# Two layers on one core: the products without use at the start of layer 1 are taken out

**Profiler page.** How to read it: one execution, slowest core, us unless ns; L and a number is a source line. 1 busy time by engine, 2 the same in 40 slices (tenths; PEclk the granted TensorE clock), 3 DMA queues, 4 the chain that set the end, 5 groups by cost and what they waited for, 6 DMA issues and landing times.

```text
span 649.0 us, 14600 instructions
## 1 busy us (share of the span) xinstructions
PE 589.8 (91%) x3767; PEld 479.8 (74%) x3768; DVE 435.4 (67%) x1567; ACT 396.3 (61%) x947; POOL 260.2 (40%) x528
## 2 busy tenths in 40 slices
PE   4599999999753999999887999999999999999995
PEld 3488888888643999999644677777777777777763
DVE  4899999999343554455346777777777777776741
ACT  3489888889622444444213776676676776666661
POOL 2224777875654221121144444333443444432210
PEclk9699999999775999999899999999999999999999
DMA  5082122212116777777100000000000000000000
GB/s 158 25 263 66 49 78 69 73 51 64 40 43 202 240 239 236 231 232 230 30 16 10 8 10 12 13 16 16 16 13 12 16 16 12 14 16 10 10 9 16
DMA packets 39170, 46.72 MB, mean 72 GB/s; under 512 B 5152, under 2 KB 30816, under 8 KB 39136
## 3 DMA queue, kind: packets, MB, share of 16 engines
q1 hardware_dynamic: 35232, 39.24, 19.6%
q0 software_dynamic: 3328, 6.82, 3.9%
q10 hardware_dynamic: 576, 0.26, 0.1%
HBM read 34.58 MB, written 7.80 MB: 65 GB/s over the span
## 4 chain that ended last, share of the span: by engine, by line
PE 45%; DVE 2%; ACT 1%; POOL 1%; issue 1%; DMA 0%; POOLq 0%; DVEq 0%; ACTq 0%
PE banks L1654 10%; PE banks L1606 9%; PE banks L1700 4%; PE banks L1595 4%; PE banks L1708 4%; PE banks L1586 3%; PE banks L1688 2%; PE banks L1563 2%; PE banks L1640 2%; PE banks L1620 1%; PE banks L1677 1%; PE banks L1628 1%; PE banks L1576 1%; DMA y_got<-sorted_y,y_idx 0%; PE banks L1670 0%
## 5 line engine op out<-in xcount | busy, mean ns | idle before, releaser
L490 ACT ACTIVATE gate<-banks,b_cols 128x128 f32<-128x128 f32 x156 | 44.6, 368 | 57.6 <-PE banks L463 57.6
L463 PE MATMUL banks<-xg_cols,w 128*128 128x128 f32 x624 | 77.7, 279 | 0.3 <-ACT xg_cols L497 0.3
L463 PEld LDWEIGHTS banks<-xg_cols,w 128*128 128x128 f32 x624 | 74.4, 195 | 0.6 <-issue 0.6
L522 DVE SCALAR_TENSOR_TENSOR hidden<-banks,b_cols,gate 128x128 f32<-128x128 f32 x156 | 44.0, 344 | 43.9 <-ACT gate L490 34.8
L1654 PE MATMUL banks<-ffn_w,act_cols 128*128 128x128 f32 x512 | 70.0, 282 | 1.4 <-ACT act_cols L1779 1.4
L1654 PEld LDWEIGHTS banks<-ffn_w,act_cols 128*128 128x128 f32 x512 | 61.9, 191 | 6.3 <-ACT act_cols L1779 5.3
L1606 PE MATMUL banks<-slots_cols,ffn_w 128*128 128x512 f32 x128 | 60.4, 595 | 0.8 <-ACT slots_cols L1833 0.8
L548 POOL DMA_DIRECT2D xg<-sorted_x x40 | 21.9, 546 | 79.7 <-PE banks L472 62.3
L1779 ACT ACTIVATE act_cols<-banks 128x512 f32<-128x512 f32 x64 | 38.2, 599 | 19.0 <-PE banks L1606 18.8
L1930 POOL TENSOR_TENSOR var_eps<-mean_var_a,eps 128x2 f32<-128x2 f32 x16 | 3.7, 233 | 108.1 <-DVE mean_var_a L1973 108.1
L453 PE MATMUL banks<-w,hidden 128*128 x312 | 41.3, 275 | 0.5 <-DVE hidden L522 0.5
(11 more groups left out here) (246 smaller groups left out, 1556.1 us busy)
## 6 DMA issues: line engine op xcount, KB each, us to landing
w<-w_dram SPq DMA_DIRECT2D x39, 512.0 KB, 4.5
xg<-sorted_x POOLq DMA_DIRECT2D x40, 64.0 KB, 3.9
sorted_y<-y_rows SPq DMA_DIRECT2D x39, 64.0 KB, 3.6
x_in_rows<-x_dram SPq DMA_DIRECT2D x16, 128.0 KB, 2.2
x_res<-x_dram SPq DMA_DIRECT2D x16, 128.0 KB, 2.1
xa<-normed SPq DMA_DIRECT2D x16, 128.0 KB, 2.0
out_dram<-final SPq DMA_DIRECT2D x16, 128.0 KB, 1.8
stage<-normed SPq DMA_DIRECT2D x14, 128.0 KB, 2.1
```

Of the source, the lines that this page charges most:

```text
L463: last = pe.matmul(bank(u, k, c * P, (c + 1) * P), w1[parity][u][:, lo:lo + P], xg_cols[u][:, :], start=True, stop=True)
L490: act.activation(gate[u][:, c, :], bank(u, 2, c * P, (c + 1) * P), ACT.Sigmoid, bias=b1_cols[:, bass.ds(e1 * GC + XC + c, 1)]).then_inc(ga ...
L522: last = dve.scalar_tensor_tensor(hidden[u][:, c, :], bank(u, 1, c * P, (c + 1) * P), b1_cols[:, bass.ds(e1 * GC + c, 1)], gate[u][:, c, : ...
```

**Timings so far.**

| what | before |
|---|---|
| median of 3 runs | 653.17 us (653.09 to 654.66) |
| profiled execution, own time | 650.64 us |
| its span in the trace | 649.0 us |
| mean granted TensorE clock | 0.964 |
| TensorE busy | 589.8 us, 91% of the span |
| VectorE busy | 435.4 us, 67% |
| ScalarE busy | 396.3 us, 61% |

**Task.**

```python
def _L1_attn_ref(x, W_qkv, qn_w, kn_w, W_out, b_out):
    q, k, v = jnp.split(x @ W_qkv, 3, axis=-1)
    q, k = rmsnorm(q, qn_w), rmsnorm(k, kn_w)
    ...                                   # 16 heads of 8; q = relu(q), k = relu(k)
    kv = jnp.einsum('bhnd,bhne->bhde', k, v)
    out = jnp.einsum('bhnd,bhde->bhne', q, kv)
    out = out / (jnp.einsum('bhnd,bhd->bhn', q, k.sum(axis=2)) + EPS_DEN)[..., None]
    ...
    return out @ W_out + b_out

def _L1_ffn_ref(x, gamma_x, gamma_slot, slot_embeds, w1, w2):
    xn, se = rms_norm(x, gamma_x), rms_norm(slot_embeds, gamma_slot)
    logits = jnp.einsum('bsd,etd->bset', xn, se)
    slots = jnp.einsum('bsd,bset->betd', xn, jax.nn.softmax(logits, axis=1))
    processed = jax.nn.gelu(slots @ w1, approximate=False) @ w2
    combine = jax.nn.softmax(logits.reshape(b, s, e * t), axis=-1)
    return jnp.einsum('bnd,bsn->bsd', processed.reshape(b, e * t, d), combine)
...
x = _layernorm(x + _L0_attn_ref(...)); x = _layernorm(x + _L0_ffn_ref(...))
x = _layernorm(x + _L1_attn_ref(...)); x = _layernorm(x + _L1_ffn_ref(...))
```

**Patch.** The helper `keep_busy` and its five calls are taken out. They issue 21 products of 128x128 by 128x512: eight in the first step with E, nine in the next, and four in the one after it. Nothing else differs.

```diff
-                    def keep_busy(times):
-                        if not b:
-                            for _ in range(times):
-                                pe.matmul(banks[:, 6, :], ident, slot_cols[:, :], start=True, stop=True)
...
                     if a:
-                        keep_busy(3 if f else 4)
                         keys_times_values()
                         turn_queries()
...
                     if a:
-                        keep_busy(0 if f else 1)
                         attention()
...
                     if a:
-                        keep_busy(0 if f else 1)
                         turn_attention()
...
                     if a:
-                        keep_busy(1)
                         attention_out()
...
                     if e:
-                        keep_busy(8 if not a else 2 if not f else 0)
                         turn_xb()
```

**Forecast.** The prediction took layer 1's start as bound by a chain of waits, not by throughput, with TensorE full behind 360 us. It summed 653.2 us, plus 8 us for the lower clock, less 2 us saved, to 659 us, range 654.3 to 665.

**Effect.** About level: a run takes 0.37% more time than it did.

The changed kernel takes 656.1 us (median of 8 runs, 655.19 to 657.71) against 653.52 us (652.66 to 655.03) for the kernel before in the same comparison. The ratio is 1.0037 with an interval of 1.0022 to 1.0052: slower by 2.6 us in the medians. The traced execution took 656.78 us with a span of 655.1 us and a mean granted clock of 0.939, where the one of before had 649.0 us and 0.964. The two spans differ by 6.1 us, more than twice the difference of the medians.

What follows compares the result with a forecast made beforehand.

Steps and rivals of the forecast that it cites:

- 8 us for the clock: Layer 1's start, 327 to 360 us: somewhat over half of the needed work runs at half clock on the path, costing 8 us.
- a chain of waits: Layer 1 from about 317 us: TensorE waits in gather, statistics, products and transposes; behind 360 us it is full.
- The 2 us saved: Removed filling that ran late, 2.74 us at 346.46 us and 1.13 us at 355.07 us; with smaller overlaps 2 us saved.
- that second place: The filling's last product, 1.13 us at 355.07 us, stands ahead of the attention's output; its removal is part of 2 us saved.
- at most 13.9 us: Needed TensorE work from 327 to 360 us; at half clock each microsecond costs nearly one more, at most 13.9 us.
- 653.2 + 8 - 2: Whole kernel: time before of 653.2 us, plus 8 us lost by the clock, less 2 us saved, gives 659 us.
- the 6 us of the prediction: Layer 1's start: the forecast net loss, 8 us for the clock less 2 us of removed delay.

**Why the prediction had the right sign and the wrong size.**

The main cause: without the filling, as I call the 21 products that are taken out, TensorE's clock is at 1.2 GHz for most of what it does in the start of layer 1. "The start" is the time from the experts' last products to the first hidden product of the slots' experts, from about 316 to 362 us before. From 327 to 360 us the granted clock was 0.60 instead of 1.00, and the needed products on the path took nearly twice their time (the first projection 2.93 instead of 1.56 us, the slots 3.78 instead of 1.98 us). That the filling's work and not its mere presence counts was shown by a kernel that kept all 21 products but with 8 columns each: 657.74 us, with the clock again at 0.60. The median shows only 2.6 us of this loss, because in most executions of the kernel before, by their mean granted clocks, it had fallen in the start too.

The prediction was 659 us, from 653.2 us, plus 8 us for the clock, less 2 us for filling that had stood ahead of needed work; the measured time is 656.1 us, slower but by 2.6 us instead of 5.8. Point by point:

- That the start is a chain of waits and that TensorE is full behind it, so that every loss there moves the end, was right: from the first hidden product of the slots' experts to the end all eight traces, of six kernels that differ in the filling alone, need 287.4 us.
- The 2 us saved were about right. From the slots' logits to keys times values, both at full clock, it took 4.40 us with the filling (344.63 to 349.03 us) and 3.39 us in a second trace of the changed kernel (347.58 to 350.97 us), 1.01 us less. At half clock the logits' shift and the attention's output behind it came 2.83 us apart with the last product of the filling between them (a second trace of the kernel before) and 0.95 us without it (the changed kernel), 1.88 us less. What that second place saves at full clock, where the prediction read it, no trace of the changed kernel shows.
- The 8 us for the clock, of at most 13.9 us by which the needed work could have grown, were an estimate that no row gave, and about right for the trace that they were set on. In the changed kernel's two traces the start grew from 45.72 to 53.47 and to 51.29 us, by 7.75 and 5.57 us net, which with the 2 us saved makes 7.6 to 9.8 us lost. In the first of them it grew by 1.6 us up to the first keys times values, by 2.1 us more up to the second sequence's logits, by 1.0 us up to the slots, and by 3.0 us at the slots and the third projection, which ran at 0.50 behind a second fall of the clock that the prediction had not placed.
- The step that failed is "653.2 + 8 - 2": it put a loss that was read from a trace with the clock at 1.00 from 327 to 360 us onto a median of executions that had lost part of that already. The traced execution took 650.64 us, below all three timed ones (653.09 to 654.66). In a second trace of the kernel before, of 654.04 us, the clock fell between 350 and 355 us in spite of the filling, stayed at 0.50 up to 360 us, and the start was 48.20 us. By the mean granted clock 39 of 46 timed runs of that kernel were like this trace (0.957 to 0.960, median 654.05 us) and seven like the first one (0.962 to 0.966, median 651.23 us). With six small products more, in the short waits between 351 and 353.4 us, the clock held and the median went to 650.65 us, 3.0 us below the kernel before (ratio 0.9963, 0.9946 to 0.9979). So the filling had brought only about half of what a held clock gives: without it 656.15 us, with it 653.63, with a held clock 650.65 in one comparison. Against the held clock the loss is 5.5 us, close to the 6 us of the prediction; 3.0 us of that were lost before the change, and the change could lose only the rest. The same estimates set on the traced 650.64 us would have given 656.6 us; that this comes within 0.5 us of the measured time is in part luck, as no row gave the 8 us.
- The rest is spread that no run here ties to the change. The experts' last product, in front of everything changed, began between 314.2 and 316.8 us in the eight traces, and it followed the place where the clock first rose in layer 0: about 314.3 us where the first product at the full clock began at 12.8 us, and 316.8 us where that was at 15.5 us. The three traces with the whole filling in were the latest three; whether that is chance stays open. The start without filling was 53.47 us in one execution and 51.29 us in another. Two traces each of the kernel before and of the changed one are too few to share out the last microsecond of the medians' difference.

**What to carry to other kernels.**

Before a loss is read from one trace, set that execution's own time beside the timed runs: if it lies outside them, something in it went otherwise, and for TensorE the granted clock by windows and the mean clock of each run show what. Filling the waits paid here by the clock that it kept, so look for the thin places that it leaves: one of them, three waits of at most 0.72 us, let the clock fall, by the runs' mean clocks in most executions, and gave half of the gain away. The clock counts only where TensorE has work: without the filling it rose between 330 and 335 us while TensorE was idle, and was down again for the next products. A product without use that stands ahead of needed work delays it: a run of three that outlasted its wait cost 1.01 us at full clock, and a single one directly ahead of work that was ready 1.88 us at half clock.

**What the runs showed of the hardware.**

The same work in the same place does not get the same clock. With TensorE busy 2.75 us of 5 between 350 and 355 us one execution of the unchanged kernel kept 1.00, and with 2.77 us of 5 another fell to 0.50; with 4.28 us of 5 it held in the trace. The clock fell there although no wait of TensorE between 350 and 355 us was longer than 0.72 us, so it took no single long wait. Where the clock first rose in layer 0 moved as well: the first product at the full clock began 12.8 to 15.5 us after the start of the span, with TensorE's first product always at 8.8 to 9.0 us, and some 300 us later the experts' last products came up to 2.55 us apart, in the same order but for two traces within 0.1 us.

The Trainium skill's page "TensorE: Matmul & The Clock Gate", section "What's actually happening", says that the monitor behind the clock runs free and does not start anew with a kernel; the traces agree, with the first product at the full clock between 12.8 and 15.5 us though TensorE began at 8.8 to 9.0 us. It also puts the penalty of the ramp up from the low level at under 1% of a typical span; that agrees, and still one fall of the clock and the way back came to 2.48 us between two traces, 0.4% of the span and nearly as much as the whole change.
